# Mixture of experts on TensorE: hidden transposes, first products, then down products within one slot

### What does this kernel compute?

```python
logits = x @ w_router.T
_, top_idx = jax.lax.top_k(logits, TOP_K)                  # TOP_K = 1
mask = jax.nn.one_hot(top_idx, E, dtype=logits.dtype).sum(axis=1)
scores = jax.nn.sigmoid(logits) * mask
masked_inputs = scores.T[:, :, None] * x[None, :, :]
gate_up = jnp.einsum('eth,ehf->etf', masked_inputs, gate_up_proj)   # 128 -> 2*256
gate, up = jnp.split(gate_up, 2, axis=-1)
expert_out = jnp.einsum('etf,efh->eth', up * jax.nn.silu(gate), down_proj)
shared = jax.nn.silu(x @ w_gate.T) * (x @ w_up.T) @ w_down.T
out = shared + expert_out.sum(axis=0)
```

### Which lines change?

TensorE's slot becomes: hidden transposes of k-4 and k-3; row transposes of k and k+1; first products of k-2 and k-1; down products of k-4 and k-3. In the second slot alone (k = 2) the row transposes stay behind the first products. A tile thus goes through three slots, and two slots in place of three follow the last row transposes. VectorE's slot becomes: copies of the hidden transposes of k-4 and k-3; copy of row transpose k, multiply k-2, copy k+1, multiply k-1; output additions of k-4 and k-3. ScalarE and GpSimd are unchanged.

```diff
--- before.py
+++ after.py
@@ -804,26 +804,31 @@
             pe.wait_ge(p1_read, len(P1_USES))
 
             def slot(r, k, n=RING, end=False):
-                if n >= 6:
-                    for i in (k - 6, k - 5):
-                        tile_down(r, i, expert_of(i), n < 8)
+                def rows():
+                    for i in (k, k + 1):
+                        tile_transpose(r, i, n < 2)
+                        load_expert(r, i)
+
+                if n >= 4:
+                    for i in (k - 4, k - 3):
+                        tile_hidden(r, i, n < 6)
+                if not end and n != 2:
+                    rows()
                 if n >= 2 and not (end and k > 0):
                     for i in (k - 2, k - 1):
                         tile_up(r, i, expert_of(i), n < 4)
-                if n >= 4 and not (end and k > 2):
+                if n == 2:
+                    rows()
+                if n >= 4:
                     for i in (k - 4, k - 3):
-                        tile_hidden(r, i, n < 6)
-                if not end:
-                    for i in (k, k + 1):
-                        tile_transpose(r, i, n < 2)
-                        load_expert(r, i)
+                        tile_down(r, i, expert_of(i), n < 6)
 
             for k in range(0, RING, 2):
                 slot(0, k, k)
             with pe.Fori(1, ROUNDS) as r:
                 for k in range(0, RING, 2):
                     slot(r, k)
-            for k in range(0, 6, 2):
+            for k in range(0, 4, 2):
                 slot(ROUNDS, k, end=True)
 
 
@@ -1392,27 +1397,24 @@
                 nc.vector.tensor_copy(xt[:, k % 2, :], [p0_bank, p1_bank][k % 2][:, 0:P]).then_inc(xt_ready, 1)
 
             def slot(r, k, n=RING, end=False):
-                if n >= 6:
-                    for i in (k - 6, k - 5):
-                        tile_y(r, i, n < 6 + YRING and r == 0)
-                if n >= 2 and not (end and k > 0):
-                    tile_mul(r, k - 2, n < 6)
-                if n >= 4 and not (end and k > 2):
-                    tile_ht(r, k - 4, n < 6)
-                    tile_ht(r, k - 3, n < 6)
-                if not end:
-                    tile_xt(r, k, n < 2)
-                if n >= 2 and not (end and k > 0):
-                    tile_mul(r, k - 1, n < 6)
-                if not end:
-                    tile_xt(r, k + 1, n < 2)
+                if n >= 4:
+                    for i in (k - 4, k - 3):
+                        tile_ht(r, i, n < 6)
+                for i in (k, k + 1):
+                    if not end:
+                        tile_xt(r, i, n < 2)
+                    if n >= 2 and not (end and k > 0):
+                        tile_mul(r, i - 2, n < 6)
+                if n >= 4:
+                    for i in (k - 4, k - 3):
+                        tile_y(r, i, n < 4 + YRING and r == 0)
 
             for k in range(0, RING, 2):
                 slot(0, k, k)
             with dve.Fori(1, ROUNDS) as r:
                 for k in range(0, RING, 2):
                     slot(r, k)
-            for k in range(0, 6, 2):
+            for k in range(0, 4, 2):
                 slot(ROUNDS, k, end=True)
```

### What does the profiler show before the change?

One profiled execution on the slowest core, in us unless ns is written; L12 is line 12 of the kernel. 1 busy time (PEld: TensorE's weight loads), 2 busy tenths in 40 slices (PEclk: granted clock), 3 DMA queues, 4 the chain that ended last, 5 costly groups with the idle time before them and its releaser, 6 DMA issues.

```text
span 306.4 us, 6502 instructions
## 1 busy us (share of the span) xinstructions
PE 265.4 (87%) x2151; PEld 128.2 (42%) x2173; DVE 226.6 (74%) x641; ACT 158.3 (52%) x300; POOL 135.3 (44%) x202
## 2 busy tenths in 40 slices
PE   7788999898879899888899889999887878999981
PEld 2433343343345354344454444433464623555541
DVE  7789588788977988998989988446788304666661
ACT  1330065675576576565677657555621106777750
POOL 2001933612976722964622323423167710555554
PEclk9999557999999999999999999999999798999997
DMA  7365308624517604508613521030012252333200
GB/s 228 110 206 153 103 0 271 167 54 140 141 57 244 174 23 140 140 26 272 178 56 105 142 55 29 28 108 0 2 43 97 103 169 76 86 105 89 60 12 0
DMA packets 29592, 32.10 MB, mean 105 GB/s; under 512 B 3720, under 2 KB 23310, under 8 KB 29548
## 3 DMA queue, kind: packets, MB, share of 16 engines
q1 hardware_dynamic: 28024, 28.53, 31.8%
q0 software_dynamic: 1536, 3.16, 3.0%
HBM read 18.67 MB, written 13.13 MB: 104 GB/s over the span
## 4 chain that ended last, share of the span: by engine, by line
PE 38%; DVE 24%; POOL 15%; issue 11%; DMA 7%; SPq 2%; ACT 2%; POOLq 0%; DVEq 0%
DVE mxp L1010 10%; PE a L770 7%; PE ot L624 6%; POOL rows_scr L1557 5%; PE b L540 4%; DMA qst<-m 3%; POOL pt L1501 3%; PE a L514 2%; PE p L556 2%; PE b L791 2%; DVE pt L1385 2%; PE a L650 1%; PE p L601 1%; PE b L781 1%; PE ot L791 1%
## 5 line engine op out<-in xcount | busy, mean ns | idle before, releaser
L837 ACT ACTIVATE pt<-b 128x512 f32<-128x512 f32 x160 | 92.2, 596 | 61.1 <-PE b L540 59.4
L1501 POOL TENSOR_SCALAR_AFFINE_SELECT pt<-pt 128x512 f32<-128x512 f32 x64 | 40.4, 644 | 92.9 <-ACT pt L837 92.9
L1010 DVE TENSOR_REDUCE mxp<-a 128x4 f32<-128x512 f32 x107 | 72.2, 685 | 9.6 <-PE a L514 4.3
L540 PE MATMUL b<-qst,kst 54*128 54x256 bf16 (+3 forms) x256 | 61.9, 313 | 8.9 <-DMA qst<-m 5.2
L624 PE MATMUL ot<-pt,vaug 128*32 128x256 f32 (+3 forms) x512 | 48.7, 454 | 5.6 <-issue 2.8
L514 PE MATMUL a<-kst,qst 48*128 48x128 bf16 (+1 forms) x342 | 43.2, 243 | 2.1 <-DVE mxp L1010 1.1
L540 PEld LDWEIGHTS b<-qst,kst 54*128 54x128 bf16 x256 | 17.9, 95 | 60.5 <-ACT pt L837 31.8
L1010 DVE TENSOR_REDUCE mxp<-b 128x4 f32<-128x512 f32 x53 | 36.3, 685 | 7.0 <-PE b L521 2.8
L1564 POOL DMA_INDIRECT out<-pt x24 | 23.3, 971 | 33.5 <-DVE pt L1378 29.9
L770 PE MATMUL a<-wgu_sb,pt 128*64 x48 | 24.2, 630 | 1.1 <-DVE pt L1392 1.1
L514 PEld LDWEIGHTS a<-kst,qst 48*128 48x128 bf16 x342 | 20.5, 98 | 9.6 <-issue 6.6
(11 more groups left out here) (195 smaller groups left out, 480.6 us busy)
## 6 DMA issues: line engine op xcount, KB each, us to landing
wgu_sb<-in_w_gu SPq DMA_DIRECT2D x16, 256.0 KB, 3.2
rows_scr<-zrow SPq DMA_DIRECT2D x12, 257.0 KB, 3.8
pt<-rows_scr SPq DMA_DIRECT2D x24, 128.5 KB, 2.2
qst<-q_scr SPq DMA_DIRECT2D x30, 96.0 KB, 3.1
kst<-k_scr SPq DMA_DIRECT2D x30, 96.0 KB, 3.3
wdn_sb<-in_w_dn SPq DMA_DIRECT2D x16, 128.0 KB, 3.4
q_scr<-parts SPq DMA_DIRECT2D x4, 384.0 KB, 2.6
k_scr<-parts SPq DMA_DIRECT2D x4, 384.0 KB, 3.6
```

Of the source, the lines that this page charges most:

```text
L540: mm = pe.matmul(to[:, col:col + KEY_WIDTH[kt]], kst[rows_z, slot_, kt * P:(kt + 1) * P], qst[rows_z, slot_, kt * P:S], start=True, stop=True,
L837: nc.scalar.activation(pt[:, u % 2, S * i:S * (i + 1)], b_ring[c % len(b_ring)][:, :], ACT.Exp, scale=SCALE).then_inc(b_read, 1)
L1010: nc.vector.tensor_reduce(to, scores, AX.X, ALU.max).then_inc(a_read, 1)
L1501: nc.gpsimd.affine_select(out=v, in_=v, pattern=[[0, HU], [1, P]], compare_op=ALU.is_ge, fill=fill, base=0, channel_multiplier=-1).then_in ...
```

### What were the times without the change?

| quantity | value |
|---|---|
| median of three runs | 306.32 us |
| profiled execution: time, span | 308.19 us, 306.4 us |
| TensorE matmul busy over the span | 265.4 us (87%) |
| silu in an expert tile (L950 ScalarE, x24) | 9.2 us, 383 ns of one |
| multiply of an expert tile (L1370 VectorE, x24) | 10.1 us, 419 ns of one; 13.8 us idle before, for L950 |
| scatter of a finished tile (L1564 GpSimd, x24) | 23.3 us, 971 ns of one |
| 246 to 248 us, granted TensorE clock | 1.00 |
| 252 to 254 us, granted TensorE clock | 0.50 |
| 260 to 290 us, granted TensorE clock | 1.00 |

### Faster or slower?

The edit cost 1.3% of the run time.

The kernel became slower: 309.38 us median against 305.44 us for the kernel before, run beside it. The ratio is 1.0127, 95% interval 1.0077 to 1.0178, or 3.9 us (2.4 to 5.4). Ratios are taken from undisturbed executions alone, medians from all.

The account below looks back on a forecast made before the run. TensorE was taken to set the pace in the expert stage. Slots -1.7, fill +0.7 and end -0.8 summed to -1.8 us, from 306.3 to 304.5 us, range 302.6 to 306.6.

Parts of the forecast that it names:

- TensorE sets the pace, and the wait of 0.17 us for the copy goes: Expert stage: TensorE bounds the 3.84 us slot; its 0.17 us idle for VectorE's copy of the transposed hidden tile disappears.
- No product is added or removed, so ten slots gain 1.7 us: Steady slots of the expert stage: unchanged products, ten times the 0.17 us wait saved, about 1.7 us gained.
- Silu and multiply fit between first products and hidden transposes, barely: Expert slots: silu (0.38 us) and multiply (0.42) let TensorE continue at 296.9, while its other work lasts to 297.0.
- The fill loses 0.7 us, as the first multiply goes behind a row copy and both are needed ahead of first products 2 and 3: Start of the expert stage: first products 2 and 3 begin at 256.7 instead of 255.66; net loss 0.7 us.
- The end gains 0.8 us: End of the expert stage: one slot-part drops out, the last four scatters start 1.6 instead of 2.4 us after last first product.
- The way to slower that I named: Ten expert slots: silu and multiply chain misses TensorE by 0.4 us each, 308.5 us; slower by over 1% given 0.11.

### Why was the prediction wrong?

The prediction was 304.5 us, 1.8 us faster than 306.3; the kernel took 309.38 us against 305.44, slower by 1.3%.

**Main cause.** TensorE's program reads two expert numbers into registers in every slot, behind the row transposes. In the old order these reads cost nothing: without them a slot took 3.84 us as before. In the new order they cost 0.64 us a slot: with both in place a slot took about 4.19 us, with one 3.78, with none 3.55, and with both moved behind the down products 3.55 again. With that move alone the new order ran at 0.9924 (0.9871 to 0.9978) of the kernel before, where it had been at 1.0127. That is about 6 us between the two, and the traces give 6.4: 5.76 over the ten intervals from the start of first products 2 to that of 22 (41.05 against 35.29) and 0.68 in the fill.

**Why there.** The new order puts the reads directly behind the hidden transposes, whose second pair waits for a multiply that ends just as TensorE arrives (multiply 269.79 + 0.42 = 270.21; hidden transposes from 270.13). TensorE itself is not delayed there: 0.49 us pass from the hidden to the row transposes with the reads in place and with the reads moved. What is held is its instruction stream, which waits, reads registers and computes addresses ahead of the engine. The views shown have no row for it, but the trace holds its instructions. In this slot the stream goes on at 270.27, 0.05 us after the multiply; it runs the two reads at 270.39 and 270.96, each 0.30 us long and each with a wait ahead of it, and reaches the first products at 271.62, 1.35 us after it went on. With the reads moved, the first products start 0.67 us after it goes on (272.99 to 273.65).

How far the stream is ahead decides, as the start of a slot's first read against the start of the transpose or product just before it in the program shows (one steady slot each). The read ran 0.23 us ahead in the new order, where the two cost 0.64 us a slot. It also ran 0.23 us ahead in the old order with the reads put behind the down products, which themselves wait for a copy; there they cost 0.72 us a slot (4.56 us against 3.84). It ran 1.56 us ahead in the old order as it was, 1.34 with the reads moved behind the down products of the new order, and 1.09 with row transposes and reads ahead of the hidden transposes; in these three the reads cost nothing. The lead that is just enough lies between 0.23 and 1.09 us and was not measured.

The Trainium skill, "Perfetto Trace Analysis", section "Sequencer Loop", says that the sequencer pushes engine instructions into a queue and executes control instructions itself. The trace agrees: the reads ran 1.09 to 1.56 us ahead of TensorE where they were free. The Trainium skill, "DMA: Bandwidth & Descriptors", section "Latency and other measured facts", puts a floor of about 600 ns on a `tensor_load`. The reads here, TENSOR_LOAD in the trace, took 0.30 us in nearly all cases, and the measurement decides.

**Step by step.**

- "TensorE sets the pace, and the wait of 0.17 us for the copy goes": right, and undersized. Without exposed reads the slot fell from 3.84 to 3.55 us, 0.29 in place of 0.17. The distance from the row transposes to the next products fell by 0.22 (0.54 to 0.32), and first products to what follows by 0.07 (1.83 to 1.76; its cause was not isolated).
- "No product is added or removed, so ten slots gain 1.7 us": this step failed. It counted products and waits and put the register reads at nothing, of which neither the page of the profile nor the timeline has a row; in the new order they cost 0.64 us a slot. Ten intervals took 41.05 us in place of 38.27: 2.8 us lost, where 1.7 was to be gained and, with the reads out of the way, 3.0 was (35.29). Nine of the ten hold reads; the tenth, in the new order, has no row transposes and took 3.3 us with the reads in place and with the reads moved.
- "Silu and multiply fit between first products and hidden transposes, barely": right for the chain itself. With the reads moved, TensorE had a matmul in flight for 24.00 of 24.00 us. But as the multiply ends just in time, the stream is held until then and has lost its lead, which I did not consider.
- "The fill loses 0.7 us, as the first multiply goes behind a row copy and both are needed ahead of first products 2 and 3": right for the order alone (the hidden transposes waited 0.61 us for the first multiply), though how much of the long first slot to set off was a guess that came out. From first products 0 to first products 2 took 3.29 us in the old order at full clock (without reads in the slots), 4.02 in the new one with the reads moved, and 4.70 with them in place. The whole loss is thus 1.4 us, half of it the reads'.
- "The end gains 0.8 us": right, 12.47 to 11.65 us from the start of first products 22 to the end of the span.
- The sum as measured: +1.4 (fill) + 2.8 (slots) - 0.8 (end) = +3.4 us, inside the 2.4 to 5.4 of the timing; it takes the fill of the kernel before at full clock, which its timed executions do not show. The way to slower that I named, a chain too long by 0.4 us a slot, had nearly the right size (308.5 us) and the wrong mechanism: TensorE never waited for the chain itself in the slots, as the stall is in the stream behind it. With the reads moved, 0.9924 of 306.3 gives 304.0 us, close to the predicted 304.5, but in part by luck: its terms in the traces are +0.7, -3.0 and -0.8 where the prediction had +0.7, -1.7 and -0.8, and the timing gave less than their sum.

### What carries over to other kernels?

When reordering an engine's program, place the register reads and other control work as well as the tensor instructions: put them behind long queued work and ahead of any wait that binds, or the engine may pay for them, as here. In the timeline their mark was idle time put down to "issue", between instructions that used to stand together. An instruction that "just makes it" was not free here, since its wait took away the lead that had hidden what the stream did next.

### What did the hardware show that was not expected?

- A register read took 0.30 us of TensorE's instruction stream wherever it stood. Two of them cost TensorE nothing, 0.64 or 0.72 us a slot depending only on their place; one cost 0.23 us.
- Idle time of TensorE just ahead of the stage went together with a lower clock in the fill. In the four executions whose first row transpose waited 0.99, 1.08, 2.56 and 2.57 us for its rows, the granted clock then fell to 0.50; in the other four, where it did not wait and the second waited at most 0.27 us, it stayed at 1.00. The kernel before is one of the first four (idle 0.99 us before 249.71, clock 0.50 from 252 to 254 us), the kernel after one of the others. This was worth about 1.4 us (4.70 against 3.29 us for the same stretch, the second without reads) and makes spans of single executions poor witnesses; the slots are better ones.
